# Experts as a list of 128-slot tiles built on chip, first-layer weights resident

### What does this kernel compute?

```python
# tok: 32 images of 36 patches, 768 -> 192, layer norm -> h
# attn: h = h + attention(layernorm(h))
logits = jnp.einsum('bld,ed->ble', x, wr)          # x: 1152 tokens of 192, 16 experts
probs = jax.nn.softmax(logits, axis=-1)
top_p, ix = jax.lax.top_k(probs, K)                # K = 2
gate = jnp.sum(jax.nn.one_hot(ix, E) * top_p[..., None], axis=-2)
h = jnp.einsum('bld,efd->blef', x, w1) + b1        # 192 -> 768
h = jax.nn.gelu(h, approximate=False)
y = jnp.einsum('blef,edf->bled', h, w2) + b2       # 768 -> 192
out = x + jnp.einsum('bled,ble->bld', y, gate)
```

### What was edited?

The counts per expert are turned on chip into a list of tiles of 128 slots: an expert takes as many tiles as its pairs fill, at least one. The list holds each tile's expert, its ring place and its column of the slot table, and the engines read these from SBUF into registers in each step. Nine tiles are always run, and then twos, up to the last tile of the list. The split first-layer weights of all 16 experts stay in SBUF, over the buffers of the attention; the first four experts are split in the last iterations of the pipeline, four more before the first tile is multiplied, and the rest during tiles 1 to 8. Second-layer weights are in a ring of eight, the first eight loaded during the pipeline. The second product of a tile comes after the first product of the next one.

```diff
-WINDOW = 256
-WT = WINDOW // P
+AHEAD = 8
+FIRST = 9
+TILES = 40
+W2_RING = 8
+RAW_RING = 2
+MORE = (EXPERTS + (PAIRS - EXPERTS) // P - FIRST + 1) // 2
...
-        w1_s = sb("w1_s", [P, 2, 2, 2, F], F16)
-        w2_s = sb("w2_s", [P, 2, FK * D + FK])
+        w1_all = sb("w1_all", [P, EXPERTS, 2, 2, F], F16)
+        w2_s = sb("w2_s", [P, W2_RING, FK * D])
...
             def iteration(at, lag):
...
+                if 6 <= at < 6 + W2_RING // 2:
+                    load_w2(2 * at - 12)
+                    load_w2(2 * at - 11)
+                if GROUPS + 1 <= at < GROUPS + 5:
+                    load_w1(RAW_RING + at - GROUPS - 1)
...
             sp.dma_start(table[:, :], slot_table.rearrange("(p s) a -> p (s a)", p=P)).then_inc(table_in, 16)
+            for e in range(RAW_RING + 4, EXPERTS):
+                load_w1(e)
...
+            def expert_tile(buf, n, half):
+                count = held(pool, n + 1)
+                pool.wait_ge(begun, 1)
+                pool.wait_ge(zg_turned, count)
+                gather(buf, n + 2)
+                give(1 - buf, n - 1, half + buf - 1)
...
+            for e in range(AHEAD // 2, AHEAD):
+                high(e, e % RAW_RING, e // RAW_RING + 1)
+            act.preload_act_table(ACT.Gelu)
...
             dve.tensor_scalar(table_z[:, :], table_h[:, :], float(TOKENS - 1), None, ALU.min).then_inc(rows_ready, 1)
+            for e in (6, 7):
+                low(e, e % RAW_RING, e + 1)
...
+            turned(0, 0)
+            turned(1, 1)
+            with dve.Fori(0, AHEAD // 2) as i:
+                for buf in (1, 0):
+                    n = i * 2 + (2 - buf)
+                    turned(1 - buf, n + 1)
+                    count = held(dve, n + AHEAD)
+                    dve.wait_ge(begun, 1)
+                    low(n + (AHEAD - 1), 1 - buf, count)
+                    add_bias(1 - buf, n - 1, i if buf else i)
...
+            def contract(buf, n):
+                ring = pe.value_load(tile_ring[0:1, bass.ds(n, 1)], min_val=0, max_val=W2_RING - 1)
+                e = pe.value_load(tile_expert[0:1, bass.ds(n, 1)], min_val=0, max_val=EXPERTS - 1)
...
+            with pe.Fori(0, more) as i:
+                for buf in (1, 0):
+                    n = i * 2 + (FIRST + 1 - buf)
+                    expand(buf, n, EXPERTS)
+                    turn_tile(1 - buf, n + 1, i + (FIRST + 1) // 2)
+                    contract(1 - buf, n - 1)
+            contract(0, more * 2 + (FIRST - 1))
```

More of the change, by code:

```diff
@@ L129, in sem, with shared @@
             return ctx.enter_context(nc.semaphore(name))
-        tokw = sb("tokw", [P, PK, D])
+        w1_all = sb("w1_all", [P, EXPERTS, 2, 2, F], F16)
+        arena = w1_all[:, AHEAD // 2:EXPERTS, :, :, :].rearrange("p e l c n -> p (e l c n)")
+        used = [0]
+        def shared(*dims, dt=F32):
+            size = 2 if dt == F16 else 1
+            first, last = used[0], used[0] + 2 * math.prod(dims) // size
+            used[0] = last
+            part = arena[:, first:last]
+            part = part if dt == F16 else part.bitcast(dt)
+            names = [chr(97 + k) for k in range(len(dims))]
+            if len(dims) == 1:
+                return part
+            return part.rearrange(f"p ({' '.join(names)}) -> p {' '.join(names)}", **dict(zip(names, dims)))
+        tokw = shared(PK, D)
         stage = sb("stage", [P, 2, 3 * INNER])
-        wqkv = sb("wqkv", [P, 2, 2, 3 * INNER], F16)
-        wo = sb("wo", [P, PK, D])
+        wqkv = shared(2, 2, 3 * INNER, dt=F16)
+        wo = shared(PK, D)
         wr_a = sb("wr_a", [P, EXPERTS])
@@ L198, in vit_block @@
         pair = sb("pair", [P, 2, TOPK], I32)
-        most = sb("most", [1, 1])
-        most_i = sb("most_i", [1, 1], I32)
-        rounds = sb("rounds", [1, 1], I32)
+        blocks_i = sb("blocks_i", [EXPERTS, 1], I32)
+        blocks_s = sb("blocks_s", [EXPERTS, 1], I32)
+        blocks = sb("blocks", [EXPERTS, 1], BF16)
+        ends = sb("ends", [EXPERTS, 1])
+        ends_i = sb("ends_i", [EXPERTS, 1], I32)
+        ended = sb("ended", [EXPERTS, TILES], BF16)
+        tile_no = sb("tile_no", [EXPERTS, TILES])
+        upto = sb("upto", [EXPERTS, EXPERTS], BF16)
+        expert_f = sb("expert_f", [1, TILES])
+        ring_f = sb("ring_f", [1, TILES])
+        col_f = sb("col_f", [1, TILES])
+        col_g = sb("col_g", [1, TILES])
+        tile_expert = sb("tile_expert", [1, TILES], I32)
+        tile_ring = sb("tile_ring", [1, TILES], I32)
+        tile_col = sb("tile_col", [1, TILES], I32)
+        twos_i = sb("twos_i", [1, 1], I32)
+        twos = sb("twos", [1, 1], I32)
         table = sb("table", [P, ROW], I32)
@@ L205, in vit_block @@
         table_z = sb("table_z", [P, ROW], I32)
-        w1_s = sb("w1_s", [P, 2, 2, 2, F], F16)
-        w2_s = sb("w2_s", [P, 2, FK * D + FK])
[L208 to L217, removed]
+        w2_s = sb("w2_s", [P, W2_RING, FK * D])
+        b1all = sb("b1all", [P, EXPERTS, FK])
+        from_row = sb("from_row", [P, 2], I32)
+        to_row = sb("to_row", [P, 2], I32)
+        zg = sb("zg", [P, 2, 2 * D], F16)
+        xt = sb("xt", [P, 2, 3, P], F16)
+        hid = sb("hid", [P, 2, FK, P])
+        y = sb("y", [P, 2, D])
+        tail = w1_all[:, :, :, :, :].rearrange("p e l c n -> p (e l c n)").bitcast(F32)
+        y_back = tail[:, 0:GROUPS * TOPK * D].rearrange("p (g n) -> p g n", g=GROUPS)
+        part = tail[:, GROUPS * TOPK * D:GROUPS * (TOPK + 1) * D].rearrange("p (g n) -> p g n", g=GROUPS)
+        second = tail[:, GROUPS * (TOPK + 1) * D:GROUPS * (TOPK + 2) * D].rearrange("p (g n) -> p g n", g=GROUPS)
         tok_ps = bank("tok_ps")
@@ L286, in vit_block @@
         all_out = sem("all_out")
[L288 to L293, removed]
+        CONSTS = 7
+        Y0 = 3
+        HID0 = 4
+        TAKEN0 = 2
         SLOTS0 = [16 * TOPK * ((GROUPS + 1 - buf) // 2) for buf in range(2)]
@@ L338, in _, with load_w1, load_w2 @@
             sp.dma_start(slot_table.rearrange("(p s) a -> p (s a)", p=P), pads[:, :]).then_inc(pads_out, 16)
[L340 to L349, removed]
+            def load_w1(e):
+                if e >= RAW_RING:
+                    sp.wait_ge(w1_low, e - RAW_RING + 1)
+                sp.dma_start(raw[:, e % RAW_RING, :], w1[e, :, :]).then_inc(w1_in[e % RAW_RING], 16)
+            def load_w2(e):
+                if due(e):
+                    sp.wait_ge(w2_in, e * 16)
+                sp.dma_start(w2_s[:, e % W2_RING, :], w2[e, :, :]).then_inc(w2_in, 16)
             def iteration(at, lag):
@@ L375, in _ @@
             sp.dma_start(table[:, :], slot_table.rearrange("(p s) a -> p (s a)", p=P)).then_inc(table_in, 16)
[L376 to L385, removed]
+            for e in range(RAW_RING + 4, EXPERTS):
+                load_w1(e)
+            sp.wait_ge(tiles_ready, 1)
+            for e in range(W2_RING, EXPERTS):
+                last = e - W2_RING
+                count = held(sp, sp.value_load(ends_i[last:last + 1, 0:1], min_val=1, max_val=TILES) + Y0)
+                sp.wait_ge(begun, 1)
+                sp.wait_ge(y_done, count)
+                load_w2(e)
+            more = sp.value_load(twos[0:1, 0:1], min_val=1, max_val=MORE)
             for buf in range(2):
-                count, count_y = held(sp, steps * 16 + 16), held(sp, steps * (16 * WT) + SLOTS0[buf])
+                count_y = held(sp, more * 16 + (SLOTS0[buf] + 16 * ((FIRST + 1 - buf) // 2)))
                 sp.wait_ge(begun, 1)
-                sp.wait_ge(w1_in[buf], count)
-                sp.wait_ge(w2_in[buf], count)
                 sp.wait_ge(scattered[buf], count_y)
@@ L526, in gather @@
                 pool.wait_ge(from_ready, count)
[L527 to L532, removed]
+                pool.indirect_dma_start(
+                    zg[:, buf, :], None, z_rows,
+                    bass.IndirectOffsetOnAxis(ap=from_row[:, buf:buf + 1], axis=0)).then_inc(zg_in[buf], 16)
@@ new lines, in give @@
+            def give(buf, n, done):
+                col = pool.value_load(tile_col[0:1, bass.ds(n, 1)], min_val=0, max_val=ROW - 1)
+                if due(done):
+                    pool.wait_ge(scattered[buf], done * 16 + SLOTS0[buf])
+                pool.tensor_copy(to_row[:, buf:buf + 1], table[:, bass.ds(col, 1)]).then_inc(to_ready, 1)
+                count, count_y = held(pool, n + 1), held(pool, n + (1 + TAKEN0))
+                pool.wait_ge(begun, 1)
+                pool.wait_ge(to_ready, count)
+                pool.wait_ge(y_ready, count_y)
+                pool.indirect_dma_start(
+                    y_rows, bass.IndirectOffsetOnAxis(ap=to_row[:, buf:buf + 1], axis=0),
+                    y[:, buf, :], None).then_inc(scattered[buf], 16)
@@ L538, in _ @@
[L538 to L565, removed]
@@ L566, in _ @@
-            halves = pool.value_load(rounds[0:1, 0:1], min_val=1, max_val=ROUNDS) * (EXPERTS // 2)
+            gather(0, 0)
+            gather(1, 1)
+            pool.wait_ge(zg_turned, 1)
```

(187 more changed lines are left out.)

172 lines of the change are left out of this document (60 added, 112 removed).

### What does the profiler show before the change?

The page is one execution under the profiler, slowest core; times in us unless marked ns, Lnnn a source line. Parts: engine busy times, 40 slices in busy tenths (PEclk is TensorE's granted clock), DMA queues, the critical chain, the costliest instruction groups (busy, mean ns, idle before and its releaser), DMA issues. The chain is left out here.

```text
span 358.9 us, 9018 instructions
## 1 busy us (share of the span) xinstructions
PE 281.3 (78%) x3220; PEld 255.0 (71%) x3220; DVE 177.5 (49%) x513; ACT 174.9 (49%) x402; POOL 200.4 (56%) x306
## 2 busy tenths in 40 slices
PE   0749999999999999996107969888969888796700
PEld 0548898899899898874105969788969887796700
DVE  1386845977877977677502322322521323233316
ACT  3303745645655666653007473736572737173313
POOL 2234425657876776678834363747663757375620
PEclk9969999999999999998556998999998999899955
DMA  7801611011071000000032473666674757467665
GB/s 295 291 33 40 216 39 41 11 40 48 11 289 59 11 2 13 14 11 9 16 114 51 154 207 116 186 206 232 216 185 134 213 191 198 134 221 172 194 215 176
DMA packets 16115, 44.90 MB, mean 125 GB/s; under 512 B 3156, under 2 KB 8084, under 8 KB 15956
## 3 DMA queue, kind: packets, MB, share of 16 engines
q1 hardware_dynamic: 11540, 35.43, 29.1%
q0 software_dynamic: 3968, 6.70, 9.1%
q10 hardware_dynamic: 576, 2.36, 1.8%
HBM read 39.47 MB, written 5.01 MB: 124 GB/s over the span
## 5 line engine op out<-in xcount | busy, mean ns | idle before, releaser
L1230 PE MATMUL score_ps<-w_s,hid 128*128 128x192 f32 x384 | 71.4, 345 | 0.0
L559 POOL DMA_INDIRECT y_rows<-y,to_row x32 | 44.2, 1380 | 45.6 <-DVE y L991 34.5
L1230 PEld LDWEIGHTS score_ps<-w_s,hid 128*128 128x128 f32 x384 | 67.2, 202 | 0.4 <-ACT hid L714 0.3
L864 DVE TENSOR_TENSOR w_s<-stage,w_s 128x1536 f16<-128x1536 f32 x17 | 30.1, 1770 | 41.6 <-ACT w_s L640 41.6
L528 POOL DMA_INDIRECT zg<-z_rows,from_row x36 | 36.0, 1000 | 19.5 <-POOL from_row L523 14.1
L714 ACT ACTIVATE hid<-fill_ps,w_s 128x256 f32<-128x256 f32 x64 | 26.8, 474 | 28.5 <-PE fill_ps L1036 28.4
L1036 PE MATMUL fill_ps<-xt,w_s 128*128 128x256 f16 x320 | 39.3, 281 | 0.9 <-DVE xt L976 0.9
L640 ACT ACTIVATE w_s<-stage 128x768 f16<-128x768 f32 x34 | 28.5, 842 | 18.8 <-DMA stage<-in_w 18.7
L1036 PEld LDWEIGHTS fill_ps<-xt,w_s 128*128 128x128 f16 x320 | 32.1, 101 | 6.3 <-issue 1.2
L1036 PE MATMUL fill_ps<-xn,wqkv 128*128 128x108 f16 (+1 forms) x660 | 36.1, 210 | 0.0
L991 DVE TENSOR_TENSOR y<-score_ps,b2all 128x384 f32<-128x384 f32 x16 | 8.9, 558 | 53.6 <-PE score_ps L1230 53.6
(11 more groups left out here) (117 smaller groups left out, 528.5 us busy)
## 6 DMA issues: line engine op xcount, KB each, us to landing
stage<-in_w SPq DMA_DIRECT2D x18, 768.0 KB, 6.2
w_s<-in_w SPq DMA_DIRECT2D x18, 579.0 KB, 3.8
patch<-in_patches SPq DMA_DIRECT2D x10, 324.0 KB, 2.9
stage<-in_w_qkv ACTq DMA_DIRECT2D x2, 768.0 KB, 6.9
b2all<-in_b SPq DMA_DIRECT2D x1, 1536.0 KB, 7.5
y_back<-y_rows SPq DMA_DIRECT2D x2, 486.0 KB
z_rows<-zs SPq DMA_DIRECT2D x10, 81.0 KB
stage<-in_w_qkv ACTq DMA_DIRECT2D x2, 384.0 KB, 11.0
```

What stands on the lines that cost most here:

```text
L559: pool.indirect_dma_start(y_rows, bass.IndirectOffsetOnAxis(ap=to_row[:, buf, t:t + 1], axis=0), y[:, buf, t, :], None).then_inc(scattered ...
L864: dve.tensor_tensor(w1_s[:, buf, 1, :, :].rearrange("p c n -> p (c n)"), w1_stage[:, buf, :], w1_s[:, buf, 0, :, :].rearrange("p c n -> p ...
L1230: mm = pe.matmul(score_ps[:, buf, t * D:(t + 1) * D], hid[:, buf, k, t * P:(t + 1) * P], w2_s[:, buf, k * D:(k + 1) * D], start=k == 0, st ...
```

### How long did it take before?

| what | us |
|---|---|
| median of 3 runs | 362.57 |
| the profiled execution's own time | 360.58 |
| its span in the trace | 358.9 |
| TensorE busy, of the span | 281.3 (78%) |
| GpSimd busy | 200.4 (56%) |
| VectorE busy | 177.5 (49%) |
| ScalarE busy | 174.9 (49%) |
| first transpose of gathered rows begins | 189.81 |
| last addition of the second bias begins | 339.01 |

### Faster or slower?

Run time went up by 18.9%.

The changed kernel takes 430.62 us (median of 4 runs, 429.85 to 431.45) against 362.75 us for the kernel before beside it: a ratio of 1.189, 95% interval 1.184 to 1.193. One of the four runs of the kernel before, 367.19 us, was slow and is left out of the ratio and its interval. The changed kernel is 68 us slower.

The account below looks back on a forecast made before the run. The prediction took the expert loop, mostly TensorE, to set most of the end: 136 + 4 + 2 - 3 = 139 us against 149, 10 to 15 us less. It predicted 350 us, 335 to 362 us in 8 of 10.

Parts of the forecast that it names:

- its sum, 139 us against 149: Expert loop and its surroundings: 136 us of tiles + 4 + 2 - 3 = 139 against 149, so 10 to 15 us less.
- The number of tiles, 27 instead of 32: Expert loop: 2304 pairs make at least 18 tiles, an estimated 26 with uneven counts, which the loop of twos makes 27.
- 30 products of 128 columns at 65 ns: TensorE, each tile: 30 f16 products scaled from 108 columns, about 65 ns each, 1.95 us.
- The sum of a tile on TensorE, 4.4 us: TensorE, each tile: 30 f16 products 1.95 us, 12 f32 records 2.2 us, three transposes 0.26 us; 4.4 us.
- 4.8 to 5.6 forecast: Time of a tile in the expert loop: 5.6 us for eight tiles and 4.8 us for nineteen, 136 us.
- The way to the other side: Expert loop: register reads and the gather's wait make all 27 tiles take 5.8 us, 157 us, about 371 us; slower 0.11.
- GpSimd's gather and scatter: GpSimd, each tile: 1.0 + 1.4 us plus copies, waits and register reads, nearly as much as TensorE's 4.4 us.
- The 32 us of it: Expert loop of the kernel before: TensorE idles 32 us behind gathered rows.
- 4 us more before the loop: Weight splits in the draining pipeline, and two loads and splits ahead of the first tile: 4 us for both.
- 3 us less at the end: End of the kernel: one last scatter instead of two, and no weight load beside the read back, give 3 us.

### Why was the prediction wrong?

The forecast was 350 us, faster (its sum, 139 us against 149, gives 352); the kernel took 430.6 us. **The main cause: the choice of expert by register put work on TensorE's own queue, in each of 27 tiles.** Two register reads ahead of the second product left TensorE's weight loads idle 47.4 us in all, and the granted clock was lower with them (0.89 over the loop against 0.99 without); register addresses made a product of the first layer take 97 ns in the mean instead of 67. With the reads taken away the kernel took 371.2 us, with fixed first-layer addresses 381.3 us, with both 365.1 us, so that together they hold 65 of the 68 us.

- *The number of tiles, 27 instead of 32.* Right: 27 scatters of 128 rows.
- *30 products of 128 columns at 65 ns, scaled from the attention's 108 columns.* This step failed. The attention has fixed addresses; here 24 of 30 weight loads have a register operation ahead of them, one every 124 ns, and 30 products took 2.9 us in the mean (97 ns each), not 1.95. With all addresses fixed they took 2.0 us, so the scaling was sound and the condition under it was not. The kernel before, given register addresses, lost nothing (362.96 against 362.71 us), since its products have 256 columns and take 117 ns: the halved tile took away what would have hidden the operations.
- *The sum of a tile on TensorE, 4.4 us, with register reads counted only on GpSimd's side.* This step failed most. The two reads on TensorE's own queue, 0.65 us each, and the register sums behind them cost 47.4/27 = 1.75 us of idle time a tile. The mean period was 7.62 us ((411.6 - 213.5)/26), against 4.8 to 5.6 forecast. Moved ahead of the next tile's first product the reads cost nearly the same (426.7 us); two of them put into the kernel before cost 16.2 us.
- *The clock, not in the sum.* It fell in some of the idle stretches: 0.89 over the loop against 0.99 with the reads away, and the second product's records took 76.5 us instead of 59.8, or 2.8 us a tile where 2.2 stood in the sum. The four together, 4.4 + 0.95 for the products + 1.75 for the reads + 0.6 for the clock, are 7.7 us, about the period measured.
- *The way to the other side, register reads and the gather's wait, 5.8 us a tile and 371 us.* The right place for the reads, but a tile took 7.6 us, a third more; "slower" had a chance of 0.11. GpSimd's gather and scatter, counted nearly as long as a tile's work on TensorE, didn't bind: GpSimd idled 126 us behind the bias addition. The gather's wait came only with the reads and register addresses away. The 32 us of it that the prediction read into the old loop are 17.6 us there; 14.6 us stand ahead of the first transpose.
- *4 us more before the loop, and 3 us less at the end.* Near: the first transpose came 6.3 us later, the end was 2.5 us shorter. After its first transpose the loop also started slowly, 17.4 us to the first bias addition against 11.4 us before; the causes of that weren't tried.

Without both costs this design still gained nothing. With both costs away, the stretch from the first transpose to the last bias addition was 345.9 - 196.6 = 149.3 us, that of the kernel before was 149.2 us. The five tiles saved were spent on a longer tile, 5.17 us against (339.01 - 201.21)/30 = 4.59 us for each 128 slots. Waits for gathered rows ahead of the transposes are 22.1 of the 149.3 us, against 17.6 of the 149.2 us of the kernel before; the rest of the difference wasn't taken apart.

The Trainium skill, page "DMA: Bandwidth & Descriptors", section "Latency and other measured facts", gives about 600 ns as the floor of a `tensor_load`. The trace differs: the TENSOR_LOAD of a register read took 0.30 us (median; 0.296 at least), and 0.65 us with the register operation and the check behind it. The Trainium skill, page "TensorE: Matmul & The Clock Gate", section "What's actually happening", gives 1.2 GHz as the clock of an idle or cold TensorE; the granted 0.50 after the idle stretch in front of a second product agrees.

### What carries over to other kernels?

A price for an instruction holds for its addressing too: before a duration is scaled to a new shape, see whether the address is fixed in the row it comes from, and whether the new shape is still long enough to hide the operations that the sequencer does for it (here 496 ns for five products). Count the register reads on the queue of the engine that binds, here TensorE, at the price of a small experiment, and try to choose by register on an engine that has time, or for several tiles at once; neither was tried here. Fewer tiles can uncover the next limit: as soon as TensorE was relieved, it waited 22.1 us for gathered rows.

### What did the runs show of the hardware?

- A register read held TensorE's sequencer 0.65 us (0.30 us the load itself), with register sums behind it about 0.8 us. The sequencer was done with 12 f32 records 1.4 us before they ended: one read behind them left 0 to 0.3 us idle, three left 1.3 to 1.9 us in the tiles shown. Behind three transposes two reads left 1.6 to 1.7 us.
- A weight load with a register address has a register operation ahead of it, 46 ns long but one every 124 ns: f16 products of 128 columns came at up to 105 ns each (20 in 2.17 us) instead of 64 (20 in 1.28 us), those of 256 columns at an unchanged 117 ns.
- Behind the reads' idle time the clock was lower in some tiles: 12 records took 3.67 us where the granted clock was 0.50 and then 0.63 in the mean, and 2.21 us at 1.00. Two small reads per expert in the kernel before cost more in slower records (8.8 us) than in idle time ahead of them (7.7 us).
